# Four groups in place of three for the hyperbolic chain of layer 1 in a four-layer graph network

### What is the reference?

```python
x = x + L0(relu(layernorm(x)), adj)      # D (A + I) D h W, bias, relu
x = x + L1(relu(layernorm(x)), adj)      # the one below
x = x + L2(relu(layernorm(x)), adj)      # D (A + I) D h W^T + b
x = x + L3(relu(layernorm(x)), adj)      # relu(A h W)

def L1(x, adj):                          # x: 4096 x 128
    h = proj(mobius_matvec(weight, x))   # tanh(|mx|/|x| * artanh(|x|)) * mx / |mx|, mx = x @ weight.T
    h = proj(mobius_add(h, hyp_bias))
    x_tangent = logmap0(h)               # artanh(|h|) * h / |h|
    support_t = adj @ x_tangent
    h = proj(expmap0(support_t))
    return proj(expmap0(relu(logmap0(h))))
```

### Which lines change?

`GROUPS` holds one entry for each group: its first slab and how many slabs it has. The last group, slabs 1 and 0 together, becomes two groups of one slab each. The order of the tiles is as before. `plan()` now has 12 more steps for a fourth group, and takes the durations of a width of one for two groups; the order of the steps on each engine is worked out anew.

```diff
-GROUPS = [(4, 4), (2, 2), (0, 2)]
+GROUPS = [(4, 4), (2, 2), (1, 1), (0, 1)]
 WIDE = TILES * max(width for _, width in GROUPS)
```

### What does the profiler show before the change?

How to read it: one execution, slowest core, us unless ns; L and a number is a source line. 1 busy time by engine, 2 the same in 40 slices (tenths; PEclk the granted TensorE clock), 3 DMA queues, 4 the chain that set the end, 5 groups by cost and what they waited for, 6 DMA issues and landing times.

```text
span 887.2 us, 10887 instructions
## 1 busy us (share of the span) xinstructions
PE 815.2 (92%) x3596; PEld 648.5 (73%) x3596; DVE 759.5 (86%) x1330; ACT 651.0 (73%) x1057; POOL 175.7 (20%) x176
## 2 busy tenths in 40 slices
PE   0279999999898999999999999989999999999998
PEld 0168778778676877677668878768778888888887
DVE  5588999988979997688787788789899998999996
ACT  3578865767898957778777677767677687786773
POOL 2123214230331210202321010432423200000000
PEclk9999999999999999999999999999999999999999
DMA  8999999978566766799787779669769979999991
GB/s 350 421 420 420 393 394 365 349 300 327 190 245 243 277 255 255 277 373 362 266 338 267 286 291 366 238 258 360 282 257 377 353 309 362 356 382 372 388 351 48
DMA packets 40664, 282.18 MB, mean 318 GB/s; under 512 B 4512, under 2 KB 4640, under 8 KB 6816
## 3 DMA queue, kind: packets, MB, share of 16 engines
q1 hardware_dynamic: 39456, 279.40, 81.8%
q10 hardware_dynamic: 1152, 2.10, 0.6%
HBM read 279.38 MB, written 2.10 MB: 317 GB/s over the span
## 4 chain that ended last, share of the span: by engine, by line
PE 49%; DVE 20%; DMA 13%; ACT 8%; POOL 5%; issue 4%; SPq 1%; ACTq 0%; DVEq 0%; POOLq 0%
PE acc L1127 15%; PE acc L1130 15%; PE acc L1129 15%; DVE lo L783 10%; DMA raw<-adj_tiles 7%; DMA raw<-adj_rows 6%; ACT hi L633 3%; ACT h L656 2%; PE acc L1121 2%; DVE stats L802 2%; POOL raw L1243 1%; POOL rstd L1218 1%; DVE relu_o L822 1%; ACT s_hi L645 1%; POOL ln_bias L1224 1%
## 5 line engine op out<-in xcount | busy, mean ns | idle before, releaser
L783 DVE TENSOR_TENSOR lo<-raw,hi 128x1024 fp32r<-128x1024 f32 x446 | 534.6, 1229 | 62.4 <-ACT hi L633 49.6
L633 ACT CAST hi<-raw 128x1024 fp32r<-128x1024 f32 x446 | 459.6, 1050 | 155.6 <-PE acc L1130 133.4
L1127 PE MATMUL acc<-hi,s_hi 128*128 128x512 f32 x972 | 389.1, 400 | 32.2 <-DVE s_lo L1042 16.8
L1130 PE MATMUL acc<-hi,s_lo 128*128 128x512 f32 x972 | 380.6, 392 | 0.0
L1129 PE MATMUL acc<-lo,s_hi 128*128 128x512 f32 x972 | 380.4, 391 | 0.0
L1127 PEld LDWEIGHTS acc<-hi,s_hi 128*128 128x128 f32 x972 | 183.8, 189 | 82.5 <-DVE lo L783 20.1
L1130 PEld LDWEIGHTS acc<-hi,s_lo 128*128 128x128 f32 x972 | 183.3, 189 | 39.1
L1129 PEld LDWEIGHTS acc<-lo,s_hi 128*128 128x128 f32 x972 | 183.7, 189 | 37.9 <-issue 1.7
L1222 POOL TENSOR_TENSOR ln_scale<-var_eps,minus_half 128x4 f32<-128x4 f32 x24 | 40.4, 1685 | 232.9 <-DVE minus_mean L812 232.9
L1243 POOL TENSOR_TENSOR raw<-raw,ident 128x128 f32<-128x128 f32 x64 | 56.0, 906 | 125.2 <-DMA raw<-adj_tiles 59.6
L656 ACT ACTIVATE h<-x,ln_bias,ln_scale 128x128 f32<-128x128 f32 x128 | 52.8, 483 | 36.1 <-POOL ln_bias L1224 36.0
(11 more groups left out here) (138 smaller groups left out, 553.9 us busy)
## 6 DMA issues: line engine op xcount, KB each, us to landing
raw<-adj_tiles SPq DMA_DIRECT2D x236, 1024.0 KB, 6.1
raw<-adj_rows SPq DMA_DIRECT2D x28, 1024.0 KB, 11.1
x<-x_rows SPq DMA_DIRECT2D x8, 256.0 KB, 9.3
out_rows<-x ACTq DMA_DIRECT2D x8, 256.0 KB, 4.6
w<-weights SPq DMA_DIRECT2D x1, 256.0 KB, 3.2
bias<-biases SPq DMA_DIRECT2D x1, 192.0 KB, 3.4
```

The costliest lines, as they stand in the source:

```text
L633: nc.scalar.copy(hi[:, NO[u] % SPLIT, :], raw[:, SLOT[n], hh * UNIT:(hh + 1) * UNIT]).then_inc(hi_ready, 1)
L783: nc.vector.tensor_tensor(lo[:, NO[u] % SPLIT, :], src, hi[:, NO[u] % SPLIT, :].bitcast(FP32), ALU.subtract).then_inc(lo_ready, 1)
L1127: nc.tensor.matmul(acc[bank][:], s_hi[layer % 2][:, j, :], a, start=run not in started, stop=False)
L1130: last = nc.tensor.matmul(acc[bank][:], s_lo[layer % 2][:, j, :], a, start=False, stop=ends)
```

### How long did it take before?

| | us |
|---|---|
| median of three runs | 896.69 (894.6 to 899.7) |
| profiled execution | 888.96, its span 887.2 |
| TensorE busy | 815.2 (92%) |
| VectorE busy | 759.5 (86%) |
| ScalarE busy | 651.0 (73%) |
| GpSimd busy | 175.7 (20%) |
| granted TensorE clock, mean | 0.996 |

### Faster or slower?

The edit cost 0.93% of the run time.

The kernel takes 904.67 us (median of six runs, 899.3 to 906.26), beside 894.42 us for the kernel before (six runs, 892.13 to 899.7). The ratio is 1.0093, with a 95% interval of 1.0062 to 1.0124. By the ratio the change costs 8.3 us (0.0093 x 894.42), by the two medians 10.25 us. The loss is clear of the noise. It is slower by over 0.5%, where about no change had been forecast.

A forecast was written before the change was run, and what follows sets the result against it. The prediction took TensorE to bound the kernel where the change acts. Up to 1 us of the extra 8.2 us exposed, against 1.0 us gained, netted about zero: 896.5 us, range 890.5 to 902.0.

The forecast's parts named there:

- TensorE bounds the stretch, and waits for an s_lo only once, 1.0 us: In 330 to 430 us TensorE is nearly always busy and waits once for a layer 1 s_lo, slab 1's, 1.0 us.
- the limit on the gain: At most the 1.0 us that TensorE waits for slab 1's s_lo, issued at 380.85 us, could be gained.
- Slab 1's s_lo comes sooner, and the 1.0 us wait goes: Slab 1's chain, run alone, has its s_lo there before 381 us, so TensorE's 1.0 us wait disappears.
- One more pass, about 50 operations at 0.17 us, costs 8.2 us of VectorE: The split adds one chain pass on VectorE: about 50 operations at 0.17 us, some 8.2 us.
- Slab 1 can begin about 340 us: Slab 1's chain, no longer waiting for slab 0, can begin about 340 us; both had started at 356.70.
- Slab 0's pass still starts at about 357: Slab 0's chain still starts at about 357 us and takes about the same 20 us.
- the 10 us of slack: Slab 0's s_lo is needed four tiles after slab 1's, so its chain has some 10 us to spare.
- 8.6 us of room in 330 to 360 absorbs the work, at most 1 us of it exposed: VectorE's room in 330 to 340 and 350 to 360, 4.8 + 3.8 us, absorbs most of the 8.2 us.
- The rival: Extra 8.2 us falls among lo halves at 340 to 350; TensorE waits: 903.9 us. Slower by over 0.5%: chance 0.19.

### Why was the prediction wrong?

**The main cause.** Splitting the last group adds a second pass of the chain, and its VectorE work comes out almost whole as lost time of TensorE, which runs out of `lo` halves. In the stretch from VectorE's update of x of slab 1 in layer 0 to its first update of x in layer 1, VectorE's busy time rises from 68.81 to 76.14 us (7.33 us), and the stretch from 87.04 to 93.64 us (6.60 us): TensorE is idle for 4.66 us more and busy for 1.94 us more, most of that at half its clock. The same work added to the kernel before, in its old order, makes the stretch 6.12 us longer and the kernel 5.2 us slower (1.0058, interval 1.0032 to 1.0084); the changed kernel with 46 of the second pass's 52 VectorE operations left out keeps only 1.90 us of the 6.60 (897.64 us, 1.0024, interval 0.9998 to 1.0049). The two parts, 5.2 and 2.1 us of the kernel's time, add up to 7.3 of the 8.3 us that the ratio gives. What makes the smaller part (3.1 us more of ScalarE's work, with two table loads, or the order) is open.

**"TensorE bounds the stretch, and waits for an s_lo only once, 1.0 us": right**, and so was the limit on the gain. **"Slab 1's s_lo comes sooner, and the 1.0 us wait goes": failed.** In the changed kernel the waits for s_lo sum to 1.1 us, 0.51 for slab 1's and a new 0.59 for slab 0's, and slab 1's came no sooner. From VectorE's update of slab 1's x to its s_lo it took 52.29 us before (380.85 - 328.56), and 52.65 us in the changed kernel (384.76 - 332.11). The pass itself ended 5.3 us sooner, counted from that update (374.64 - 332.11 = 42.5 us, before 376.43 - 328.56 = 47.9), but from its end to the s_lo it took 10.1 us in place of 4.4. ScalarE was busy for 9.85 us of 370 to 380 and 9.95 of 380 to 390, and it got to slab 1's rows at 378.39 and to their rounding at 384.12, behind halves, the squares of slab 0's m and steps of slab 0's own pass.

**"One more pass, about 50 operations at 0.17 us, costs 8.2 us of VectorE": right in size**, though 50 times 0.17 is 8.5; the stretch shows 52 operations and 7.33 us, since some of them overlap. A small operation takes 0.17 us at eight columns and 0.16 at four, so the halves of a split group cost two whole passes. The Trainium skill, "VectorE: DVE Perf Modes", in the section on the fixed extra latency of each instruction, gives a measured fixed term of about 150 cycles beside the one that grows with the columns; by that, at the 0.96 GHz it gives, an estimate of 0.16 us a step, the trace agrees.

**"Slab 1 can begin about 340 us": the first step that failed.** Only the first operation came then (339.26). The next needs m, slab 1's product with the weight. The planner, `plan()`, had never made that early: its lead-in on TensorE stood at 351.6 us in the kernel before, and stands at 354.2 us in the changed one, though h was there by 334.3 and 337.9 us. I took the pass to be ready when h was. Slab 1 had little to win there: in the kernel before, the squares of its m were done at 358.44 us and those of slab 0 at 362.13, so that it waited for slab 0 for 3.7 us only. In the changed kernel the pass went on at 359.63, so both passes fell into the last 30 us before their tiles.

**"Slab 0's pass still starts at about 357": failed too.** It started at 374.60, behind the other's last step, because all passes share their scratch rows and run one after the other; and the planner ranks slab 0's steps lower once its tiles alone, and not slab 1's, wait for them. It took 22.7 us, and its s_lo at 402.58 us was waited for: the 10 us of slack were gone. With slab 0's turn (its product in layer 0) put back to its old place, the pass still began only behind the other, 45.1 us into the stretch.

**"8.6 us of room in 330 to 360 absorbs the work, at most 1 us of it exposed": the step that decided.** The stretch grew by 6.60 us. I summed VectorE's idle time as if any of it could be used. A piece of work can use it only when its inputs are there, and it must not hold up the halves. In the changed kernel the fourth step of slab 0's pass occupies VectorE without a break from 385.62 to 389.5 us; TensorE works through a half in 1.36 us, is dry from 387.2 and waits 3.56 us. With slab 1's product about 10 us earlier, that slab's pass was absorbed, with no wait of TensorE before 387 us, and the kernel still took 901.69 us (1.0074, interval 1.0046 to 1.0102), as slab 0's pass did not move up with it (its second step 45.1 us into the stretch, 45.5 in the changed kernel). Forcing both up moved the wait to 352 us and made it 6.38 us long (905.89 us); setting slab 0's fourth step behind five halves turned the wait for lo into one of 6.29 us for slab 0's s_lo (903.58 us); putting slab 0's turn back to its old place left 901.45 us. Over these four orders the stretch took 92.7 to 96.2 us, beside 87.0 before. That no order at all could absorb the second pass is not shown; no kernel was run in which the fourth step, 3.9 us in one piece, was cut in two with halves between.

**What the sum left out.** A dry TensorE costs more than the wait. In the changed kernel, behind the wait of 3.56 us, its granted clock was 0.50 in 391 to 394 us, the 1.2 GHz level, and matmuls started 0.43 us apart in place of 0.23: seven of them, 1.4 us (an estimate, 7 x 0.20). The Trainium skill, "TensorE: Matmul & The Clock Gate", Part 1, says that the gate grants half or all of the clock and that activity sets which; the trace agrees with both levels.

**The rival.** The strongest way to the other side, 903.9 us with nearly all of the pass exposed, is what happened, in the size (904.67 us) and in the kind (TensorE out of lo halves), though at 382 to 391 us and not at 340 to 350. That its figure came so close is in part luck: it took 8.2 us of waiting, and the stretch showed 4.66 us more idle time and 1.94 us more in slower matmuls. Slower by over 0.5% deserved more than a chance of 0.19: in 380 to 390 us VectorE was 99% busy before the change (9.92 of 10 us), and that is where the second pass's tail went.

### What carries over to other kernels?

Idle time of an engine is room only where the new work has its inputs and where a consumer has enough buffered to live through it; sum the idle time between "inputs there" and "result needed", not over the neighbourhood. Splitting a batch of tiny operations nearly doubles their cost, since each costs about the same at four columns (0.16 us) as at eight (0.17); it can pay only if the half that is split off can start early, so check what its last input really waits for in the trace before. An early start alone was not enough here. And take the loss at the bounding engine with its clock: a wait can be followed by matmuls at half rate.

### What did the runs show that was not expected?

- The clock fell behind waits of TensorE of 3.56, 3.89, 4.79, 6.29 and 6.38 us. The wait of 3.31 us in the kernel with slab 0's turn put back was not followed by such a fall: the granted clock stayed at 1.00, and the next matmuls started 0.23 to 0.34 us apart.
- On GpSimd a root of the chain has no large fixed part: its time was 1.01 us at four columns, 1.64 at eight and 2.90 at sixteen in most executions of it (single ones took 2.05 at four and 2.68 at eight). So the split cost GpSimd little, 10.72 us busy in the stretch after 10.54, while VectorE took 7.33 us more and ScalarE 3.46 (70.44 - 66.98).
- Eight kernels that share the order of instructions up to VectorE's update of slab 1's x reached it between 328.6 and 337.5 us in their profiled executions, which differ by more than the whole effect. The stretch with fixed ends separated the kernels where the spans did not.
- Within a pass, VectorE's operations start 0.20 us apart where each needs the one before it (361.76, 361.95, 362.15 us in the kernel after) and 0.07 to 0.08 us apart where they don't (359.63, 359.71, 359.78 us), at a duration of 0.16 to 0.17 us in both cases. So a run of dependent steps costs 0.20 us a step, more than the duration of one.
